# Four-tile f32 matmuls in an LSTM-GRU kernel, a bank of its own for the output gate, and the r product taken of An and Pz

## What was changed

Every matmul is cut into four, each with 32 columns of weights (`STRIP`) and 32 output partitions. The recurrent product is one f32 product of `Wh_s` and `H`, with no parts. The output gate has its own PSUM bank, its own semaphore and its own tanh, and its product follows those of i, f and g. The r product of a step is no longer taken of G: since G = Pz - 0.5 An, it is gU_r of Pz plus `gU_r_neg` (half of it, negated) of An, each added to the bank when its factor is there. The tanh of z stands ahead of the tanh of c in ScalarE's order, and An ahead of H on VectorE. The zero matmuls of a slot go into the LSTM's bank, behind the gates' tanh.

```diff
-        Wh_part = sb("Wh_part", [P, 3, NG * P], BF16)
-        Wh_left = sb("Wh_left", [P, NG * P])
+        Wh_s = sb("Wh_s", [P, NG * P])
+        gU_r_neg = sb("gU_r_neg", [P, P])
...
-        rh_ps = [bank("rh_ps0"), bank("rh_ps1")]
-        z_ps = [bank("z_ps0"), bank("z_ps1")]
+        o_ps = bank("o_ps")
+        r_ps = [bank("r_ps0"), bank("r_ps1")]
+        hz_ps = [bank("hz_ps0"), bank("hz_ps1")]
         y_ps = bank("y_ps")
-        idle_ps = bank("idle_ps")
...
             def mm(out_, lhsT, rhs):
-                return nc.tensor.matmul(out_, lhsT, rhs, start=False, stop=False, skip_group_check=True)
+                for c in range(0, P, STRIP):
+                    last = nc.tensor.matmul(out_[c:c + STRIP], lhsT[:, c:c + STRIP], rhs, start=False, stop=False,
+                                            skip_group_check=True)
+                return last
...
+            def fill(t, n, cols=BANK):
+
+                if t < T:
+                    pe.wait_ge(gates_ready, t + 1)
+                for _ in range(n):
+                    mm(lstm_ps[min(t + 1, T - 1) // TG % 2][:, 0:cols], busy[:, :].to_broadcast([P, P]),
+                       busy[:, :].to_broadcast([P, cols]))
...
-                    pe.wait_ge(h_hi_ready, t)
-                    for gate in range(NG):
-                        for part in range(3):
-                            recurrent(t, gate, part, 0)
-                    pe.wait_ge(h_lo_ready, t)
-                    for gate in range(NG):
-                        for part in range(2):
-                            last = recurrent(t, gate, part, 1)
+                    pe.wait_ge(h_ready, t)
+                    for gate in IFG:
+                        last = recurrent(t, gate)
                     last.then_inc(lstm_pre, 1)
+                    if s_ == 0 and k + 1 < Q:
+                        pe.wait_ge(o_seeded, k)
+                    recurrent(t, O).then_inc(o_pre, 1)
...
+                if g >= 1:
+
+                    if g == 1:
+                        pe.wait_ge(gu_ready, 2)
+                    pe.wait_ge(pz_ready, g)
+                    mm(r_cols(g), gU[:, 0, :], Pz[:, (g - 1) % 2, :]).then_inc(r_pre, 1)
+                    pe.wait_ge(g_ready, g + 1)
+                    mm(z_cols(g), gU[:, 1, :], g_cols(g - 1)).then_inc(z_pre, 1)
...
                 if g >= 1:
 
                     pe.wait_ge(rh_ready, g)
+                    pe.wait_ge(z_ready, g + 1)
                     mm(hh_cols(g), gU[:, 2, :], RH[:, g % 2, :]).then_inc(hh_pre, 1)
+                if 0 <= g < T - 1:
+                    pe.wait_ge(an_ready, g + 1)
+                    mm(r_cols(g + 1), gU_r_neg[:, :], An[:, g % 2, :])
 
                 if 2 <= t < T - 1:
-                    keep_busy(1, FILL)
+                    fill(t, 1, FILL)
                 if t >= T - 1:
-                    keep_busy(2)
+                    fill(t, 2)
...
+                    act.wait_ge(o_pre, t + 1)
+                    nc.scalar.activation(gate_o[:, t % 2, :], gate_cols(t // TG, O)[:, t % TG, :],
+                                         ACT.Tanh).then_inc(o_ready, 1)
```

More of the change, by code:

```diff
@@ L6 @@
 BF16 = mybir.dt.bfloat16
-F16 = mybir.dt.float16
 ALU = mybir.AluOpType
@@ L34, in lstm_then_gru_residual @@
     NG = 4
-    L = NG * N
+    L = 3 * N
     TG = P // N
@@ L38, in lstm_then_gru_residual @@
     LAG = 2
+    STRIP = 32
     BUSY = 4
@@ L75, in lstm_then_gru_residual @@
         gU = sb("gU", [P, 3, P])
+        gU_r_neg = sb("gU_r_neg", [P, P])
         gb = sb("gb", [P, 3])
-        V_rh = sb("V_rh", [P, 2, 2, N])
-        V_z = sb("V_z", [P, 2, N])
+        V_r = sb("V_r", [P, 2, N])
+        V_hz = sb("V_hz", [P, 2, 2, N])
         b_cols = sb("b_cols", [P, NG])
-        b_wide = sb("b_wide", [P, TG, NG, N])
-        gates = sb("gates", [P, 2, 5 * N])
+        b_ifg = sb("b_ifg", [P, TG, 3, N])
+        b_o = sb("b_o", [P, TG, N])
+        gates = sb("gates", [P, 2, 4 * N])
+        gate_o = sb("gate_o", [P, 2, N])
         vu = sb("vu", [P, 2, 2 * N])
@@ L85, in lstm_then_gru_residual @@
         H = sb("H", [P, TG * N])
-        H_part = sb("H_part", [P, 2, 2, N], F16)
         X1 = sb("X1", [P, TG * N])
@@ L100, in lstm_then_gru_residual @@
         lstm_ps = [bank("lstm_ps0"), bank("lstm_ps1")]
-        rh_ps = [bank("rh_ps0"), bank("rh_ps1")]
-        z_ps = [bank("z_ps0"), bank("z_ps1")]
+        o_ps = bank("o_ps")
+        r_ps = [bank("r_ps0"), bank("r_ps1")]
+        hz_ps = [bank("hz_ps0"), bank("hz_ps1")]
         y_ps = bank("y_ps")
-        idle_ps = bank("idle_ps")
         cond_ps = y_ps
-        xT_ps = [rh_ps[0], z_ps[0], z_ps[1]]
+        xT_ps = [r_ps[0], hz_ps[0], hz_ps[1]]
         XT_GROUPS = [(0, 1), (1, 4), (4, Q)]
@@ L133, in lstm_then_gru_residual @@
         wx_ready = sem("wx_ready")
-        wh_step = sem("wh_step")
-        wh_left_ready = sem("wh_left_ready")
         wh_ready = sem("wh_ready")
@@ L144, in lstm_then_gru_residual @@
         c_ready = sem("c_ready")
-        h_hi_ready = sem("h_hi_ready")
         h_ready = sem("h_ready")
-        h_lo_ready = sem("h_lo_ready")
         g_ready = sem("g_ready")
         lstm_pre = sem("lstm_pre")
+        o_pre = sem("o_pre")
         gates_ready = sem("gates_ready")
+        o_ready = sem("o_ready")
+        o_seeded = sem("o_seeded")
+        an_ready = sem("an_ready")
         vu_ready = sem("vu_ready")
@@ L171, in lstm_then_gru_residual @@
         block = ctx.enter_context(nc.Block())
+        O = 2
+        IFG = (0, 1, 3)
         def gate_cols(k, g):
-            return lstm_ps[k % 2][:, :].rearrange("p (t w) -> p t w", t=TG)[:, :, g * N:(g + 1) * N]
+            if g == O:
+                return o_ps[:, k % 2 * TG * N:(k % 2 + 1) * TG * N].rearrange("p (t w) -> p t w", t=TG)
+            c = IFG.index(g) * N
+            return lstm_ps[k % 2][:, 0:TG * L].rearrange("p (t w) -> p t w", t=TG)[:, :, c:c + N]
         def r_cols(g):
-            return rh_ps[g // 2 % 2][:, g % 2 * 2 * N:g % 2 * 2 * N + N]
+            return r_ps[g // 2 % 2][:, g % 2 * N:g % 2 * N + N]
         def hh_cols(g):
-            return rh_ps[g // 2 % 2][:, g % 2 * 2 * N + N:g % 2 * 2 * N + 2 * N]
+            return hz_ps[g // 2 % 2][:, g % 2 * 2 * N:g % 2 * 2 * N + N]
         def z_cols(g):
-            return z_ps[g // 2 % 2][:, g % 2 * N:g % 2 * N + N]
+            return hz_ps[g // 2 % 2][:, g % 2 * 2 * N + N:g % 2 * 2 * N + 2 * N]
         def g_cols(g):
@@ L234, in _ @@
             for g in range(NG):
[L235 to L240, removed]
+                nc.gpsimd.tensor_scalar(b_o[:, :, :] if g == O else b_ifg[:, :, IFG.index(g), :], b_over_group(g),
+                                        gate_scale(g), None, ALU.mult).then_inc(b_ready, 1)
             def slot(t):
@@ L271, in seed_lstm, with seed_o @@
             def seed_lstm(k):
-                nc.scalar.copy(lstm_ps[k % 2][:, :], b_wide[:, :, :, :].rearrange("p t g n -> p (t g n)")
+                nc.scalar.copy(lstm_ps[k % 2][:, 0:TG * L], b_ifg[:, :, :, :].rearrange("p t g n -> p (t g n)")
                                ).then_inc(lstm_seeded, 1)
+            def seed_o(k):
+                nc.scalar.copy(o_ps[:, k % 2 * TG * N:(k % 2 + 1) * TG * N], b_o[:, :, :].rearrange("p t n -> p (t n)")
+                               ).then_inc(o_seeded, 1)
             def seed_gru(p):
-                nc.scalar.copy(rh_ps[p % 2][:, 0:4 * N], V_rh[:, :, :, :].rearrange("p t g n -> p (t g n)")
+                nc.scalar.copy(hz_ps[p % 2][:, 0:4 * N], V_hz[:, :, :, :].rearrange("p t g n -> p (t g n)")
                                ).then_inc(gru_seeded, 1)
-                nc.scalar.copy(z_ps[p % 2][:, 0:2 * N], V_z[:, :, :].rearrange("p t n -> p (t n)")
+                nc.scalar.copy(r_ps[p % 2][:, 0:2 * N], V_r[:, :, :].rearrange("p t n -> p (t n)")
                                ).then_inc(gru_seeded, 1)
@@ L294, in x2_copy @@
                 nc.scalar.mul(X2[:, a * P:e * P], xT_ps[i][:, 0:(e - a) * P], 2.0).then_inc(x2_ready, 1)
[L297 to L300, removed]
             def slot(t):
@@ L312, in slot @@
                     nc.scalar.activation(tr[:, g % 2, :], r_cols(g), ACT.Tanh).then_inc(r_ready, 1)
+                if g >= 0:
+                    act.wait_ge(z_pre, g + 1)
+                    nc.scalar.activation(tz[:, g % 2, :], z_cols(g), ACT.Tanh).then_inc(z_ready, 1)
                 if t < T:
@@ L317, in slot @@
                                          scale=0.5).then_inc(th_ready, 1)
+                    if t % TG == TG - 1 and t // TG + 2 < Q:
+                        act.wait_ge(o_ready, t + 1)
+                        seed_o(t // TG + 2)
                 if g >= 0:
-                    act.wait_ge(z_pre, g + 1)
-                    nc.scalar.activation(tz[:, g % 2, :], z_cols(g), ACT.Tanh).then_inc(z_ready, 1)
                     act.wait_ge(hh_pre, g + 1)
@@ L327, in slot @@
                     act.wait_ge(b_ready, NG)
-                    act.wait_ge(opened, 2)
```

(131 more changed lines are left out.)

## What the kernel has to compute

```python
# layer 1, h0 = cond, c0 = 0
a = x_t @ Wx + b + prev_h @ Wh
i, f, o = sigmoid(a[:, :H]), sigmoid(a[:, H:2*H]), sigmoid(a[:, 2*H:3*H])
g = tanh(a[:, 3*H:])
next_c = f * prev_c + i * g
next_h = o * tanh(next_c)
x = x + hs                      # residual
# layer 2, h0 = 0, v* = cond @ C* + b*
z = sigmoid(x_t @ W_z + h @ U_z + vz)
r = sigmoid(x_t @ W_r + h @ U_r + vr)
hh = tanh(x_t @ W + (r * h) @ U + vh)
h_new = (1 - z) * h + z * hh
out = x + out_gru
```

## The kernel as it stood

| what | value |
|---|---|
| time, median of 3 runs | 87.07 us (86.85 to 87.84) |
| span of the profiled execution | 85.7 us |
| PE (matmul) busy | 79.8 us, 93% |
| PEld (weight load) busy | 73.7 us, 86% |
| DVE busy | 54.6 us, 64% |
| ACT busy | 44.3 us, 52% |
| POOL busy | 10.6 us, 12% |
| share of PE in the chain that ended last | 83% |

### One profiled run, no edit

One profiled execution on the slowest core, in us unless ns is written; L12 is line 12 of the kernel. 1 busy time (PEld: TensorE's weight loads), 2 busy tenths in 40 slices (PEclk: granted clock), 3 DMA queues, 4 the chain that ended last, 5 costly groups with the idle time before them and its releaser, 6 DMA issues.

```text
span 85.7 us, 2842 instructions
## 1 busy us (share of the span) xinstructions
PE 79.8 (93%) x1072; PEld 73.7 (86%) x1074; DVE 54.6 (64%) x315; ACT 44.3 (52%) x209; POOL 10.6 (12%) x30
## 2 busy tenths in 40 slices
PE   5798999999999999999999999999999998999930
PEld 2157989999999999999999999999999998977510
DVE  0432477477777877777787778777777787764330
ACT  1530465467566646664666466646664646462300
POOL 5960301010101010101010101010101010100000
PEclk9999999999999999999999999999999999999998
DMA  0899400000000000000001000100010001000101
GB/s 0 217 268 185 105 0 0 8 0 4 0 11 0 10 21 8 0 25 6 8 0 31 11 0 0 31 8 0 0 31 8 4 0 38 0 0 5 30 0 31
DMA packets 4417, 2.36 MB, mean 28 GB/s; under 512 B 1252, under 2 KB 4100, under 8 KB 4404
## 3 DMA queue, kind: packets, MB, share of 16 engines
q1 hardware_dynamic: 3732, 1.97, 10.0%
q0 software_dynamic: 96, 0.20, 0.8%
q10 hardware_dynamic: 576, 0.02, 0.4%
HBM read 1.66 MB, written 0.52 MB: 25 GB/s over the span
## 4 chain that ended last, share of the span: by engine, by line
PE 83%; DMA 7%; DVE 3%; SPq 1%; ACT 1%; issue 1%
PE lstm_ps L466 29%; PE rh_ps L466 27%; PE z_ps L466 12%; DMA Wh_raw<-in_L_cond_Wh_dram 7%; PE idle_ps L490 6%; PE y_ps L466 3%; PE y_ps L629 2%; PE z_ps L473 2%; PE y_ps L554 1%; SPq L204 1%; ACT hh L323 1%; DVE G L353 1%; DVE Pz L353 1%; SPq L205 0%; DVE RH L353 0%
## 5 line engine op out<-in xcount | busy, mean ns | idle before, releaser
L466 PE MATMUL lstm_ps<-H_part,Wh_part 128*128 128x32 f16 x620 | 20.5, 177 | 0.0
L466 PEld LDWEIGHTS lstm_ps<-H_part,Wh_part 128*128 128x128 bf16 x620 | 19.7, 96 | 0.5 <-issue 0.3
L490 PE MATMUL idle_ps<-busy 128*128 128x320 bf16 (+1 forms) x45 | 15.2, 368 | 0.0
L466 PE MATMUL rh_ps<-X,gW 128*128 128x64 f32 x64 | 13.9, 300 | 0.1
L353 DVE SCALAR_TENSOR_TENSOR vu<-gates 128x64 f32<-128x64 f32 x32 | 7.3, 228 | 9.6 <-ACT gates L307 9.0
L256 POOL TENSOR_TENSOR X<-X,H 128x64 f32<-128x64 f32 x16 | 5.2, 327 | 61.6 <-PE rh_ps L466 35.0
L307 ACT ACTIVATE gates<-lstm_ps 128x128 f32<-128x128 f32 x32 | 8.9, 277 | 7.2 <-PE lstm_ps L466 5.5
L466 PE MATMUL rh_ps<-G,gU 128*128 128x32 f32 x62 | 12.1, 277 | 0.2
L466 PE MATMUL z_ps<-G,gU 128*128 128x32 f32 x62 | 11.6, 269 | 0.0
L323 ACT ACTIVATE hh<-rh_ps 128x32 f32<-128x32 f32 x32 | 6.3, 197 | 10.1 <-PE rh_ps L466 10.1
L466 PE MATMUL lstm_ps<-X,Wx_s 128*128 128x128 f32 x56 | 11.4, 308 | 0.0
(11 more groups left out here) (74 smaller groups left out, 113.8 us busy)
## 6 DMA issues: line engine op xcount, KB each, us to landing
out_dram<-y_rows SPq DMA_DIRECT2D x8, 64.0 KB
x_rows<-in_x_dram SPq DMA_DIRECT2D x4, 112.0 KB, 4.6
Wx_raw<-in_L_cond_Wx_dram SPq DMA_DIRECT2D x1, 256.0 KB, 3.2
Wh_raw<-in_L_cond_Wh_dram SPq DMA_DIRECT2D x1, 256.0 KB, 5.9
x_rows<-in_x_dram SPq DMA_DIRECT2D x1, 64.0 KB
gU_raw<-in_L_cond_U_r_dram POOLq DMA_DIRECT2D x1, 64.0 KB, 3.6
gU_raw<-in_L_cond_U_z_dram POOLq DMA_DIRECT2D x1, 64.0 KB, 4.0
gU_raw<-in_L_cond_U_dram POOLq DMA_DIRECT2D x1, 64.0 KB, 4.7
```

Of the source, the lines that this page charges most:

```text
L466: return nc.tensor.matmul(out_, lhsT, rhs, start=False, stop=False, skip_group_check=True)
L490: return nc.tensor.matmul(bank_[:, 0:cols], busy[:, :].to_broadcast([P, P]), busy[:, :].to_broadcast([P, cols]), start=True, stop=True, sk ...
```

## Expected

Bound by TensorE, busy over 90%, and the LSTM's loop together. Thirty steps times 0.32 us saved is 9.6; 87.1 - 9.6 = 77.5, plus half a microsecond for the fuller ScalarE queue: 78 us, range 73 to 87.

## Timing with the edit

Change in run time: +20.0%.

The changed kernel takes 105.13 us (104.28 to 106.19, four executions) against 87.45 us before; the ratio is 1.200, with a 95% interval of 1.190 to 1.210. It is slower by a fifth. Executions of one kernel differ by 1 to 4%; times here are medians over all of them, ratios are of the undisturbed ones.

What follows compares the result with a forecast made beforehand.

Steps and rivals of the forecast that it cites:

- The LSTM's loop of 1.75 us a step: The LSTM's recurrent loop: a step falls from about 2.0 us (2.07 measured) to about 1.75 us.
- the leg from weight load to tanh: Part of an LSTM step before the gates' tanh: about 3 x 0.12 + 0.07 = 0.43 us instead of 0.70.
- 0.43 + 1.30 - 0.03: LSTM step: 0.43 us before the tanh, 1.30 from tanh to next weight load, 0.03 off for a narrower tanh.
- TensorE's own load of 1.3 to 1.5 us a step, "and fits": TensorE: some 11 f32 matmuls a step take 1.3 to 1.5 us, which fits in the step of about 1.75.
- The other side named (97 us): TensorE: tiles hardly overlap or it falls to starting pace; 2.4 us a step, about 97 us; slower by over 1%: 0.19.
- ScalarE's and the GRU's order "fits too": ScalarE gains an activation of about 0.2 us, th stands behind tz; r from Pz and An shortens the GRU's chain; expected to fit.
- The start, left out of the sum: Preparation at the start: it loses its splitting of Wh; no size was given and it was not counted.

## Afterwards

### Why the prediction was wrong

The main cause: TensorE waits for its instructions. Cutting every matmul into four raised its weight loads and matmuls from 2,146 to 6,152, and they reach it in blocks of 256, one block in 3.93 us on average: 24 blocks are 94 of the 105 us. The chain of waits has 24% in "issue", in gaps of about 1.0 to 2.0 us, 254 weight loads and matmuls apart, and each gap ends 1.2 to 1.6 us after an instruction packet has come. With column tiles of 64 instead of 32, half the instructions in the same order, the gaps are gone and the kernel takes 80.78 us, faster than before the change. With 928 more matmuls and weight loads for the same zero columns the changed kernel takes 118.44, 13.3 us more for 3.6 blocks (14.2 at 3.93 us each). With column tiles of 64 the same cutting up of the zero matmul adds 464 and costs only 1.5 us (82.29), since blocks are not waited for there.

- **The LSTM's loop of 1.75 us a step.** Right as a whole, in part by luck. Steps without a gap took 1.75 us, and the leg from weight load to tanh 0.47 us where 0.43 was forecast. But the forecast made it of three matmuls at 0.12 us and 0.07 for the rest, and the trace shows three at 0.06 and 0.29 for the rest: two misses that cancel. The forecast's own terms, 0.43 + 1.30 - 0.03, add up to 1.70 besides, not to 1.75. The Trainium skill, in "TensorEngine Tiling (Array Packing)", Tiling Modes, says that tiles load weights and multiply in parallel; the trace agrees, with 0.06 us for four tiles against 0.22 for a whole matmul, close to the 0.055 of a full overlap.
- **TensorE's own load of 1.3 to 1.5 us a step, "and fits".** This is the step that failed. It counted the time in which TensorE works on the matmuls and not how many weight loads and matmuls they are: 184 a step against 66. At one block of 256 in 3.93 us these want 2.8 us a step, which is what the steps took (2.84), while 66 want 1.0 us, under the 2.07 us of a step before. The page before had the numbers to work from: 2,146 records and 8 instruction packets of 16 KB; the rate limit itself it did not show, since nothing waited for it.
- **The other side named (97 us).** Wrong in its cause: the tiles did overlap. The clock did fall (0.5 in about 24 us of the profiled span), but those stretches went at 14.0 to 16.7 ns a weight load or matmul against 14.1 to 15.3 at the full clock, so it costs this kernel little as long as blocks are what is waited for: its executions at a mean clock of 0.884 and 0.927 took 106.19 and 104.28 us, and without its zero matmuls one at 0.793 took 104.54.
- **ScalarE's and the GRU's order "fits too".** Right, as far as the runs show: with the same order and column tiles of 64 the steps took 1.87 and 2.0 us in turn, against 2.07 before the change.
- **The start, left out of the sum.** In the profiles the first gates' tanh came at 7.0 us instead of 9.95, but the second at 11.1 instead of 12.8, so that some 1.7 us were gained and given back many times over. How much of it comes from Wh no longer being split no run shows.

The Trainium skill, in "Runtime: NRT & Kernel Launch", Instruction fetch mechanics, gives instruction blocks of 16 KB, 256 instructions, with the next one fetched while the present one runs. The traces agree on the size, and on one block being fetched ahead. It calls the price of crossing into a block mostly hidden; here that holds only while a block lasts longer than the fetch: at 5.6 us a block (column tiles of 64) no gap is seen, and at 3.9 the gaps are 1.0 to 2.0 us each. The measurement decides.

Of the 3.9 us of a block, its packet is busy for only 0.9 to 1.4. Another 1.2 to 1.6 us pass from its end until TensorE goes on, and then 1.05 to 1.85 us until the next packet starts. What happens in these two stretches stays open.

### What to carry to other kernels

Beside an engine's time, count its instructions: a change that cuts work into many small instructions is to be checked against the rate at which they arrive (here one block of 256 in 3.9 us, 15 ns an instruction, weight loads and matmuls counted apart and an f32 tile as two of each). "Issue" gaps of about a microsecond on a busy engine, a fixed number of instructions apart, and a growing packet count in the instruction queue are the sign. Take the coarsest cut that overlaps well enough: f32 matmuls in two column tiles started 0.12 us apart where those in four started 0.06 apart, but with half the instructions, and the kernel with two was the faster by 24 us. And do not mix whole and tiled matmuls without need: with only the recurrent products left in four tiles the kernel had 18 blocks instead of 24, and yet took 100.24 us, not the 81 to 85 that the blocks alone would give.

### What the runs showed of the hardware that was not expected

- Instruction delivery to TensorE as the limit of a whole kernel: 3,317, 3,305 and 3,392 weight loads and matmuls in the same 52 us in three kernels with different work (the change, more zero matmuls, no zero matmuls).
- Column tiles of f32 overlap almost fully: from one 128 x 128 by 128 x 32 product to the next it was 0.22 us untiled, 0.12 in two tiles and 0.06 in four.
- A change between four tiles and whole matmuls cost some 0.15 us each way: 0.20 us instead of 0.06 into a whole matmul, and an estimated 0.16 us behind two whole ones.
- Only one block of instructions is on its way at a time: in the changed kernel a packet started 1.05 to 1.85 us after the gap for the one before it had ended.
- The changed order with every matmul whole and in f32 had the granted clock at 0.5 (1.2 GHz) from 22.5 us to the end, with TensorE 94% busy; its steps took 4.1 to 5.7 us there against 2.4 to 2.6 at the full clock, and the kernel 172.19 us. Before the change TensorE was as busy, 93%, with the bf16 recurrent product in the mix, and the clock stayed at 1.00 (2.4 GHz) from 18 to 70 us. Which difference between the two kernels decides it is not shown.
